# A macaron transformer block on eight cores: three of the input transfers issued by ScalarE, x first on SyncE

### What is the reference?

```python
# x: (8, 256, 256), float32
x = x + 0.5 * ffn(layernorm(x))          # router + base + LoRA
x = x + attention(layernorm(x))          # 16 heads, latent queries and keys, rotary
x = x + 0.5 * ffn(layernorm(x))

def ffn(x):
    logits = repeat(sigmoid(x @ router_W.T), 2) + biases      # 64 values of a row
    sparse = top 8 of logits, the others 0
    gating = sparse / sum(sparse) * 8
    return x @ base_W.T + 2.0 * ((x @ A.T) * gating @ B.T)

def attention(x):
    q = rmsnorm(x @ w_qa.T, g_qa) @ w_qb.T                    # 16 heads of 128 + 64
    ckv, k_pe = split(x @ w_kva.T)                            # 64 + 64
    k, v = split(rmsnorm(ckv, g_kva) @ w_kvb.T)
    p = softmax(causal(rotary(q) @ rotary(k).T * 192 ** -0.5))
    return (p @ v) @ w_o.T
```

### What does the change do?

SyncE issues x first and the identity second. The transfers of the ffn weights, of the biases and gains and of the LoRA weights leave SyncE's list and stand at the head of ScalarE's program. The order of the other transfers is kept.

```diff
@@ sync
             heads = [slice(half * HALF_HEADS, (half + 1) * HALF_HEADS) for half in range(2)]
+            load(x_sb[:], x, x_loaded)
             load(consts[:, 0:C_MASK], consts_in[:, 0:C_MASK], ident_loaded)
-            load(x_sb[:], x, x_loaded)
-            load(fw[:], ffn_w, ffn_w_loaded)
             load(wk_raw[:], wk, wk_loaded)
-            load(gains[:], gains_in, gains_loaded)
-            load(lora_t[:], lora_b, lora_loaded)
             load(qb_nope[:, heads[0]], qb_nope_in[:, heads[0]], qb_nope_loaded[0])
             load(qkv_wt[:], qkv_w, qkv_w_loaded)
@@ scalar
+            act.dma_start(fw[:], ffn_w).then_inc(ffn_w_loaded, 16)
+            act.dma_start(gains[:], gains_in).then_inc(gains_loaded, 16)
+            act.dma_start(lora_t[:], lora_b).then_inc(lora_loaded, 16)
             act.wait_ge(pool_consts, 3)
             nc.scalar.activation(table_warm[:], nhalf[:], ACT.Exp)
             for stage, t, i in stages("scalar"):
```

### What does the profiler show before the change?

One profiled execution on the slowest core, in us unless ns is written; L12 is line 12 of the kernel. 1 busy time (PEld: TensorE's weight loads), 2 busy tenths in 40 slices (PEclk: granted clock), 3 DMA queues, 4 the chain that ended last, 5 costly groups with the idle time before them and its releaser, 6 DMA issues.

```text
span 79.7 us, 1880 instructions; the slowest of 8 cores (78.1 to 79.7 us)
## 1 busy us (share of the span) xinstructions
PE 72.7 (91%) x628; PEld 61.1 (77%) x628; DVE 52.9 (66%) x234; ACT 46.5 (58%) x140; POOL 25.4 (32%) x49
## 2 busy tenths in 40 slices
PE   4965999999999999999999999999999999839960
PEld 4954994788877776998858889799998898727530
DVE  0026295764639839594899699998988971597340
ACT  6101401545896276999598999998845994112010
POOL 2006300319899773756337100035000040031000
PEclk9999999999999999999999999999999999997599
DMA  0989998999999600000000000000000000000003
GB/s 25 98 244 293 292 252 176 225 337 341 341 324 341 292 41 0 0 4 0 0 8 0 4 0 0 0 4 0 8 0 0 0 0 8 0 0 0 0 0 132
DMA packets 2505, 7.56 MB, mean 95 GB/s; under 512 B 256, under 2 KB 832, under 8 KB 2368
## 3 DMA queue, kind: packets, MB, share of 16 engines
q1 hardware_dynamic: 2496, 7.44, 32.3%
HBM read 7.18 MB, written 0.26 MB: 93 GB/s over the span
## 4 chain that ended last, share of the span: by engine, by line
PE 82%; DMA 5%; DVE 5%; issue 3%; ACT 1%; SPq 0%
PE bank L751 16%; PE bank L858 13%; PE bank L885 12%; PE bank L916 7%; PE bank L771 6%; PE bank L824 5%; DMA x_sb<-in_x 5%; PE bank L839 5%; PE bank L939 4%; PE bank L931 4%; PE bank L780 3%; PE bank L795 3%; PE bank L762 2%; PE bank L934 2%; DVE f_st L536 1%
## 5 line engine op out<-in xcount | busy, mean ns | idle before, releaser
L448 ACT ACTIVATE qb_nope<-qb_nope,low 128x128 f32<-128x128 f32 (+1 forms) x32 | 14.3, 452 | 0.0
L667 DVE CUSTOM_DVE_ANT_0 qb_nope<-bank,consts 128x128 f32<-128x128 f32 (+1 forms) x32 | 9.8, 352 | 1.4 <-issue 1.4
L939 PE MATMUL bank<-warm_src 128*128 128x128 f32 x52 | 9.1, 322 | 1.1 <-POOL rms_eps L307 1.1
L347 POOL TENSOR_TENSOR qr<-qnat,consts 128x256 f32<-128x256 f32 x8 | 6.0, 755 | 10.8 <-ACT qnat L431 10.8
L939 PEld LDWEIGHTS bank<-warm_src 128*128 128x128 f32 x52 | 8.2, 233 | 1.6 <-POOL rms_eps L307 1.0
L457 ACT COPY probT<-bank 128x512 f32<-128x512 f32 x12 | 7.0, 582 | 3.1 <-PE bank L751 1.8
L682 DVE TENSOR_TENSOR qb_nope<-qb_nope,inv 128x512 f32<-128x512 f32 x12 | 8.2, 683 | 0.1
L351 POOL TENSOR_TENSOR qnat<-qr 128x256 f32<-128x256 f32 x8 | 6.5, 816 | 4.8 <-DVE qr L656 4.7
L751 PE MATMUL bank<-consts,qb_nope 128*128 128x128 f32 x48 | 7.4, 277 | 0.0
L431 ACT ACTIVATE qnat<-bank,rms 128x512 f32<-128x512 f32 x8 | 5.5, 687 | 3.0 <-PE bank L858 3.0
L916 PE MATMUL bank<-probT,kc 128*64 128x128 f32 x96 | 6.7, 278 | 0.0
(11 more groups left out here) (152 smaller groups left out, 184.3 us busy)
## 6 DMA issues: line engine op xcount, KB each, us to landing
wo_t<-in_wo_t SPq DMA_DIRECT2D x1, 2048.0 KB, 21.6
qb_nope<-in_qb_nope SPq DMA_DIRECT2D x2, 768.0 KB, 11.6
rotary_raw<-in_rotary SPq DMA_DIRECT2D x2, 512.0 KB, 13.8
wk_raw<-in_wk SPq DMA_DIRECT2D x1, 512.0 KB, 6.7
wv_raw<-in_wv SPq DMA_DIRECT2D x1, 512.0 KB, 16.9
fw<-in_ffn_w SPq DMA_DIRECT2D x1, 352.0 KB, 5.0
qkv_wt<-in_qkv_w SPq DMA_DIRECT2D x1, 320.0 KB, 9.9
x_sb<-in_x SPq DMA_DIRECT2D x1, 256.0 KB, 4.3
```

Of the source, the lines that this page charges most:

```text
L347: nc.gpsimd.tensor_tensor(qr1[:, n % 2], qnat[:, n % QBUF, :, KL:KD], cos_t[:, t, :].unsqueeze(1).broadcast_to([P, HG, DR]), ALU.mult).the ...
L448: last = nc.scalar.activation(prob[:, n % BUF, part], neg[:, n % BUF, part], ACT.Exp, scale=-1.0, bias=low[:, t, h:h + 1], accum_out=den[: ...
L667: last = nc.vector.tensor_tensor_reduce(neg[:, n % BUF, part], score_ps[n % 2][:, part], mask[:, S - width:S], 1.0, BIG, ALU.add, ALU.min, ...
L939: mm(score_ps[1][:, 0:P], warm_src[:], warm_src[:], start=True, stop=True)
```

### What were the times without the change?

| | before |
|---|---|
| median of 3 runs | 81.94 us (81.40 to 82.25) |
| the profiled execution | 81.54 us |
| its span on the slowest core | 79.7 us (cores: 78.1 to 79.7) |
| TensorE matmul busy | 72.7 us (91%) |
| VectorE busy | 52.9 us (66%) |
| ScalarE busy | 46.5 us (58%) |
| mean granted TensorE clock | 0.973 to 0.998 of full speed |
| chain that ended last | TensorE 82%, DMA 5%, VectorE 5%, issue 3%, ScalarE 1% |
| moved in all | 7.56 MB |

### What happened to the run time?

Change in run time: +1.3%.

| | before | changed |
|---|---|---|
| median of 5 runs each | 82.05 us (81.40 to 82.42) | 83.17 us (82.49 to 83.79) |
| ratio to before, 95% interval | 1 | 1.0133 (1.0073 to 1.0193) |
| profiled execution | 81.54 us | 82.49 us |
| spans of the cores | 78.1 to 79.7 us | 78.2 to 80.6 us |

The kernel became 1.3% slower, 1.1 us.

The account below looks back on a forecast made before the run. The prediction took TensorE to bound the kernel nearly from x's landing. With -0.3 us for x's landing and 0 for later loads and ScalarE's issues, 81.94 - 0.3 gave 81.6 us, range 80.8 to 82.8 us.

Parts of the forecast that it names:

- What bounds the kernel: TensorE binds nearly from x's landing at 5.13 us; only x's landing or a late weight can move the end.
- x lands at 4.5 to 5.1 us, 0.3 us earlier: At the start, x issued 0.43 us earlier, sharing evenly with the ffn weights: -0.3 us, between 0 and -0.45.
- The bounds of the sum: The range given to the gain from the landing of x at the start: between 0 and -0.45 us.
- The identity should not bind: Before the first transpose: identity, now behind x, lands at 5.2 to 5.6 us, transpose starts at 6.33 (about 5.9): no loss.
- Later loads and ScalarE's issues, put at 0: Later loads start some 1.4 us sooner but TensorE did not wait for them: 0; ScalarE, idle until 6.8 us: no cost.
- The other side: At the start, x lands only with the ffn weights, about 6.2 us, 1.1 us later: 83.0 us; slower by over 1%: 0.24.

Follow-up runs that it names:

- the table first: The changed kernel, but ScalarE loads its table and runs its first activation before issuing its three transfers; 82.33 us, ratio 1.012 to the kernel before.
- more fills: The changed kernel with 8 more matmuls without use on TensorE ahead of the first transpose; 82.03 us, ratio 1.002 to the kernel before.

### Why was the prediction wrong?

The main cause of the measured loss is that ScalarE issued the 352 KB of ffn weights at 0.73 us, at the same moment as SyncE issued x. With those weights alone put back on SyncE's queue behind x and the identity, and the rest of the change kept, the kernel took 81.27 us, ratio 0.988 to before, in place of 83.17 us, ratio 1.013. Point by point:

- **What bounds the kernel.** The prediction put TensorE's chain behind the landing of x, so that the change could act only through x or a late transfer. That held for the chain at the start: on the slowest core x landed at 5.92 us, on the slowest core before at 5.12, and the chain moved with it. It did not hold as a rule for the time: x came latest on core 2, at 6.22 us, and that core, whose clock held, took 79.5 us, less than the slowest core before. What TensorE's clock does in the meantime counts as well.
- **x lands at 4.5 to 5.1 us, 0.3 us earlier. This is the step that failed.** It assumed that two queues share evenly and that x is complete when some 512 KB have gone through. No core showed that: x landed only 0.2 to 1.0 us ahead of the ffn weights, when about 750 to 900 KB had been moved (core 4: 132 GB/s over 5.92 us, 781 KB). On four cores the forecast time came in all the same (4.5 to 4.9 us), by luck, as these cores moved their data faster than the kernel before had; on the other four x landed at 5.5 to 6.2 us. The time goes by the slowest core. The bounds of the sum, 0 to -0.45 us, also left out part of the working's own 4.5 us, which would be -0.6. What fits every run, for the transfers of the first feed-forward part, is that landings follow the order of issue over both queues: when the identity was put first again, so that the ffn weights were issued 0.43 us before x, they landed at 4.0 to 5.0 us and x at 6.4 to 7.3, and the kernel took 85.40 us; when they were issued 0.3 us after x, x landed at 3.4 to 4.1 us. The order is that of the landings; later transfers move data in between, as in the kernel before, where 528 KB had gone through when x landed on core 1, though the identity and x are 320 KB. How the 16 DMA engines divide their time within such a stretch was not looked into.
- **A page that bears on it.** The Trainium skill, "DMA: Bandwidth & Descriptors", section "Issuing engines are not separate DMA queues", says that transfers started by different engines run on the same 16 DMA engines and interleave. The landings agree: the ffn weights on the other queue delayed x. It adds that issuing from several engines only saves the sequencer's time for the issue; here the choice of engine for one 352 KB transfer moved the kernel by 2.6%, since leaving SyncE's list let that transfer start 0.9 us earlier, together with x.
- **The identity should not bind.** Forecast at 5.2 to 5.6 us, it landed at 7.0 to 7.3 us on four cores and was the last to come for the first transpose on three of them. In the changed kernel it held the first transpose of core 4 by 0.15 us, and the chain ran past it, over the second transpose, which waited for x. It came to matter once x was repaired: with ScalarE's issues 0.3 us later the first transpose waited up to 1.71 us for the identity and the kernel gained nothing clear (ratio 1.012). That the identity was the cause there is read from the waits.
- **A term was missing: the clock of TensorE.** It is the larger part of what the slowest core lost. On cores 0 and 4 TensorE had done its fills, the matmuls without use, by 5.35 us and stood 1.8 us; some 0.7 us after it began again its granted clock was 0.50, the 1.2 GHz level, until about 11 us. That cost 1.48 us in the same matmuls, more than the 0.8 us of x. On core 2 x came later still, but the fills ended at 6.11 us, TensorE stood 1.37 us, and the clock held. With 8 more matmuls without use ahead of the first transpose the clock stayed at 1.00, x landed as late as 6.3 us, and the kernel took 82.03 us, ratio 1.002. Cores whose mean granted clock was 0.985 or more were still 0.9 us longer than such cores of the kernel before (median span 79.6 against 78.7 us), so a late start had its price; it was made up for by fewer spans below that clock, 13 of 80 against 93 of 200.
- **Why 2.3 us on the slowest core became 1.1 us of the kernel.** The slowest cores before (79.5 to 79.7 us) had lost their clock near the end (0.86 to 0.88 from 60 us on). The two cores that fell early kept 0.94 there. Core 4 went from 78.5 to 80.6 us, the slowest span only from 79.7 to 80.6 us. Why the clock falls at the end on some cores and not on others was not tried.
- **Later loads and ScalarE's issues, put at 0.** In the changed kernel, on the two slowest cores, TensorE waited for none of these later loads, and ScalarE's issues only moved its table load to 2.2 to 3.5 us, far ahead of its first copy at 7.57. It is not a rule: with the identity moved to ScalarE as well, the big attention weights were issued beside the ffn weights and the gains, both came late, and the kernel took 88.89 us.
- **The other side.** The prediction's strongest way to slower was that x lands only with the ffn weights, and 83.0 us. On half of the cores x did land near the ffn weights, at 5.5 to 6.2 us, and 83.17 us was measured. That the size came out so near is partly luck: it had one term, 1.1 us of x, where the slowest core lost 0.8 us by x and 1.48 us by the clock, and part of that did not reach the kernel's time.

### What carries over to other kernels?

A second issuing engine does not give a transfer a lane of its own: write the issues of all queues in one list by time and read it as the order in which the transfers land. Here 0.3 us between two issues was enough to set that order. If a queue is to be freed, do it with small transfers that are needed soon (here 129 KB, ratio 0.988 together with x first; x first alone gave 0.994, and the two are not clearly apart), and keep a large one behind what the first engine waits for. And before an arrival is allowed to slip by 1 us, look at what TensorE does in that time; if it runs dry, the clock can cost more than the delay, here 1.48 us beside 0.8.

### What did the runs show of the hardware?

- **One core of each neighbouring pair is served later.** In the three profiles in which the ffn weights were issued by ScalarE at or just after the start with x first (the changed kernel, the table first, more fills), exactly one core of each of the pairs 0/1, 2/3, 4/5 and 6/7 had them at 4.6 to 5.2 us and its partner at 6.2 to 7.4 us; which one changed from run to run. In the kernel before all eight had them at 6.6 to 7.2 us. The Trainium skill, "HBM Reference", section "Specifications (TRN2)", says that the two cores of a pair share the bandwidth of one memory domain. The pairing in these landings agrees with a shared resource; why one partner comes first was not tried.
- **A small transfer is not a quick one.** The 65 KB of gains took 2.9 to 4.0 us when issued first beside x. They took 10.3 to 11.9 us when issued beside a 768 KB one, 0.5 us behind 512 KB on SyncE's queue and 352 KB on their own; which of these held them was not separated.
- **The table load does not hold ScalarE's queue.** A transfer written after the first activation was issued at 1.03 us, while the load ran from 0.73 to 2.01 us.
- **An idle time of 1.7 us did not always cost the clock.** Core 3 of the kernel with the table first idled for 1.71 us and kept 1.00; cores 0 and 4 of the changed kernel idled for 1.8 us and then 0.3 us more between the two transposes, and lost it. Core 2 idled for 1.37 and then 0.31 us and kept it.
